# Two deep attention stages rebuilt on a ring of score slots, with shared value projections, softmax sums by a stationary of ones, and an output projection for two heads in columns

### What is the reference?

```
k, v = split(x @ Wkv)            # 64 columns each, shared by 8 heads
q = x @ Wq                        # 8 heads of 64
p = softmax(q @ k.T * 64**-0.5)   # 1024 x 1024 for each batch and head
out = concat_heads(p @ v) @ Wo    # 512 -> 128
```

### What does the change do?

The function `attention_stage` gives way to `deep_attention_stage` in both layers. The jobs are unrolled. Maxima and scores of 1024 columns take turns in a ring of three slots of two banks, with the maxima 11 steps ahead; a step is one tile of 128 rows or keys, eight to a job. One single bank, `work`, serves in turn the projections, the transposed maxima, the value tiles, the sums and the output projections: TensorE waits before each use until the last one has been read. Values of eight heads come from one product of 512 columns per tile of tokens; the copies of rounded queries and keys between partition halves are DMAs; the maxima are reduced over 1024 columns in one instruction. The sums of the probabilities are made by a stationary of ones, so that they stand in columns beside the value products; VectorE takes the reciprocal of 128 x 512 and multiplies; two heads fill 128 partitions and are projected together, and VectorE adds the result in columns, which are transposed into rows at the end of the stage.

```diff
@@ -864,629 +864,393 @@
-def attention_stage(nc, per, name, kind, n_heads, dim, scale, w_o, *, heads=None, weights=None, x_init=True):
...
+def deep_attention_stage(nc, per, name, n_heads, v_heads, scale, w_q, w_k, w_v, w_o, plus_x):
+    D = 64
+    PAIRS, JOBS = n_heads // 2, BATCH * n_heads
+    GROUP = 8
+    V_WIDE = min(v_heads, GROUP) * D
+    BUFS, RING, P_RING = 3, 3, 4
+    N = JOBS * QB
+    LAG = QB + 3
+    ROWS_AT, SPLIT_AT, VALUES_AT, OUT_AT = 1, (3, 4), (5, 6), (0, 2)
+    SAVE_AT, SUMS_AT = 2, 4
+    LAST = N + LAG + QB
+    low, high = slice(0, D), slice(D, P)
...
+        slots = st.ps("slots", [P, RING, 2, HALF])
+        outs = st.ps("outs", [P, HALF])
+        work = st.ps("work", [P, HALF])
...
+        def max_place(m):
+            return m if m < LAG else 2 * m - LAG
+        def score_place(s):
+            return LAG + 2 * s + 1 if s + LAG < N else N + s
...
+            def repeat_highs(n):
+                k = n % BUFS
+                sp.wait_ge(rounded, 4 * (n + 1))
+                sp.dma_start(keys[k][low, :].bitcast(F32), keys[k][high, :].bitcast(F32)).then_inc(keys_in, 16)
+                sp.dma_start(queries_b[k][high, :].bitcast(F32), queries[k][low, :].bitcast(F32)).then_inc(queries_in, 16)
+            def rows_of(n):
+                sp.wait_ge(rows_copied, n + 1)
+                sp.dma_start(queries_b[n % BUFS][0:1, :].bitcast(F32), max_rows[n % 2][:, :]).then_inc(rows_in, 16)
...
+                first = probs[:, (s - 1) % P_RING, :] if i == 1 else prob_sum[n % 2][:, :]
+                nc.gpsimd.tensor_tensor(prob_sum[n % 2][:, :], first, probs[:, s % P_RING, :], ALU.add).then_inc(summed, 1)
...
         @block.tensor
         def _(pe):
+            work_free = None
+            def take_work(read):
+                nonlocal work_free
+                if work_free:
+                    pe.wait_ge(*work_free)
+                work_free = read
...
+                wait_for_slot(pe, max_place(m))
+                for c in range(2):
+                    last = nc.tensor.matmul(slots[:, max_place(m) % RING, c, :], queries[k][:, j * P:(j + 1) * P],
+                                            keys[k][:, half(c)], start=True, stop=True)
+                last.then_inc(max_filled, 1)
...
+                wait_for_slot(pe, score_place(s))
+                at = slots[:, score_place(s) % RING, :, :]
+                for c in range(2):
+                    nc.tensor.matmul(at[:, c, :], keys[k][:, j * P:(j + 1) * P], queries[k][:, half(c)],
+                                     start=True, stop=False)
+                for c in range(2):
+                    last = nc.tensor.matmul(at[:, c, :], keys_b[k][:, j * P:(j + 1) * P], queries_b[k][:, half(c)],
+                                            start=False, stop=True)
+                last.then_inc(scores_filled, 1)
...
+            def value_products(v):
+                n, j = divmod(v, QB)
+                g = n // GROUP
+                pe.wait_ge(exp_done, v + 1)
+                if j == 0:
+                    pe.wait_ge(v_copied, QB * (g + 1))
+                    if n:
+                        pe.wait_ge(saved, n)
+                at = (n % GROUP) * D if V_WIDE > D else 0
+                for c in range(2):
+                    last = nc.tensor.matmul(outs[c * D:(c + 1) * D, :], values[g % 2][:, j, at:at + D],
+                                            probs[:, v % P_RING, half(c)], start=j == 0, stop=j == QB - 1,
+                                            skip_group_check=True)
+                last.then_inc(values_done, 1)
+            def sums(m):
+                take_work((recip_done, m + 1))
+                pe.wait_ge(summed, (QB - 1) * (m + 1))
+                for c in range(2):
+                    last = nc.tensor.matmul(work[c * D:(c + 1) * D, :], ones[:, :], prob_sum[m % 2][:, half(c)],
                                             start=True, stop=True)
+                last.then_inc(sums_done, 1)
+            def turn_max(n):
+                take_work((rows_copied, n + 1))
+                pe.wait_ge(maxed, QB * (n + 1))
+                nc.tensor.transpose(work[0:QB, 0:P], neg_max[n % 2][:, :].bitcast(F32), per.ident[:, :]).then_inc(turned, 1)
+            def project(n, c):
+                b, h = divmod(n, n_heads)
+                take_work((lows_done, 4 * n + 2 * c + 2))
+                nc.tensor.matmul(work[:, :], w_qk[:, h, :, :].rearrange("p a d -> p (a d)"),
+                                 per.x_cols[:, b * SEQ + c * HALF:b * SEQ + (c + 1) * HALF],
+                                 start=True, stop=True).then_inc(projected, 1)
+            def project_values(x):
+                g, t = divmod(x, QB)
+                b, h = divmod(g * GROUP, n_heads)
+                take_work((v_copied, x + 1))
+                wide = w_vs[:, :, :].rearrange("p h d -> p (h d)")
+                at = h * D if v_heads > 1 else 0
+                nc.tensor.matmul(work[:, 0:V_WIDE], per.x_cols[:, b * SEQ + t * P:b * SEQ + (t + 1) * P],
+                                 wide[:, at:at + V_WIDE], start=True, stop=True).then_inc(v_done, 1)
+            def project_out(p, c):
+                take_work((added, 2 * p + c + 1))
+                pe.wait_ge(scaled, 4 * (p + 1))
+                nc.tensor.matmul(work[:, :], w_out[:, p % PAIRS, :], out_pair[p % 2][:, half(c)],
+                                 start=True, stop=True).then_inc(out_done, 1)
...
+                n, i = divmod(step, QB)
+                s = step - LAG
+                if step < N:
+                    max_slot(step)
+                if s >= 0 and s % 2 == 0:
+                    for v in (s - 4, s - 3):
+                        if 0 <= v < N:
+                            value_products(v)
+                if s >= QB and s % QB == SUMS_AT:
+                    sums(s // QB - 1)
+                if 0 <= s < N:
+                    score_slot(s)
+                if i == ROWS_AT and 1 <= n <= JOBS:
+                    turn_max(n - 1)
+                if i in SPLIT_AT and n + 1 < JOBS:
+                    project(n + 1, SPLIT_AT.index(i))
+                for x in value_tiles(step):
+                    project_values(x)
+                if i in OUT_AT and n >= 4 and n % 2 == 0:
+                    project_out((n - 4) // 2, OUT_AT.index(i))
+            for t in range(TILES):
...
+            def round_high(n, c):
+                act.wait_ge(projected, 2 * n + c + 1)
+                k = n % BUFS
+                nc.scalar.activation(queries[k][low, half(c)], work[low, :], ACT.Copy).then_inc(rounded, 1)
+                nc.scalar.activation(keys[k][high, half(c)], work[high, :], ACT.Copy).then_inc(rounded, 1)
...
+            def save(m):
+                act.wait_ge(values_done, QB * (m + 1))
+                if m >= 2:
+                    act.wait_ge(scaled, 2 * (m - 1))
...
+            def take_lows(n, c):
+                k = n % BUFS
+                dve.wait_ge(rounded, 4 * n + 2 * c + 2)
+                nc.vector.tensor_tensor(queries[k][high, half(c)], work[low, :], queries[k][low, half(c)].bitcast(F32),
+                                        ALU.subtract).then_inc(lows_done, 1)
+                nc.vector.tensor_tensor(keys_b[k][high, half(c)], work[high, :], keys[k][high, half(c)].bitcast(F32),
...
+            def scale_out(m):
+                p, e = divmod(m, 2)
+                dve.wait_ge(sums_done, m + 1)
+                if m:
+                    dve.wait_ge(scaled, 2 * m)
+                nc.vector.reciprocal(recip[:, :], work[:, :]).then_inc(recip_done, 1)
+                dve.wait_ge(recip_done, m + 1)
+                dve.wait_ge(saved, m + 1)
+                if p >= 2:
+                    dve.wait_ge(out_done, 2 * (p - 1))
+                for c in range(2):
+                    part = slice(c * D, (c + 1) * D)
+                    nc.vector.tensor_tensor(out_pair[p % 2][e * D:(e + 1) * D, half(c)], out_raw[m % 2][part, :],
+                                            recip[part, :], ALU.mult).then_inc(scaled, 1)
+            def add_out(p, c):
+                dve.wait_ge(out_done, 2 * p + c + 1)
+                b, at = p // PAIRS, (p // PAIRS) * SEQ + c * HALF
+                to = acc_cols[:, at:at + HALF]
+                if p % PAIRS == 0:
+                    nc.vector.tensor_copy(to, work[:, :]).then_inc(added, 1)
                 else:
+                    dve.wait_ge(added, 2 * p + c - 1)
+                    nc.vector.tensor_tensor(to, work[:, :], to, ALU.add).then_inc(added, 1)
...
+                if step < N:
+                    dve.wait_ge(max_filled, step + 1)
+                    if i == 0 and n >= 2:
+                        dve.wait_ge(turned, n - 1)
+                    nc.vector.tensor_reduce(neg_max[n % 2][:, i:i + 1], slots[:, max_place(step) % RING, :, :], AX.XY,
+                                            ALU.max, negate=True).then_inc(maxed, 1)
+                if s >= QB and s % QB == SUMS_AT:
```

(215 more changed lines are left out.)

300 lines of the change are left out of this document (49 added, 251 removed).

### What does the profiler show before the change?

How to read it: one execution, slowest core, us unless ns; L and a number is a source line. 1 busy time by engine, 2 the same in 40 slices (tenths; PEclk the granted TensorE clock), 3 DMA queues, 4 the chain that set the end, 5 groups by cost and what they waited for, 6 DMA issues and landing times. The chain is left out here.

```text
span 3114.5 us, 44436 instructions
## 1 busy us (share of the span) xinstructions
PE 2574.1 (83%) x14549; PEld 1536.6 (49%) x14549; DVE 1684.8 (54%) x3350; ACT 1204.0 (39%) x1930; POOL 1098.8 (35%) x672
## 2 busy tenths in 40 slices
PE   4888885399982752999995796999999999999697
PEld 2333333266661651455553684455555555555344
DVE  6888863365643223566665455566666666665301
ACT  1566671166651221343332221434434444344221
POOL 2000000243433122466664101555555555555200
PEclk7899996686785995899998796999999999999898
DMA  2111100400002460000000000000000000000100
GB/s 48 16 17 17 19 5 5 142 28 24 27 11 67 147 181 21 2 2 2 1 1 2 21 21 15 2 3 1 1 3 1 1 3 1 1 3 1 39 0 14
DMA packets 76815, 71.56 MB, mean 23 GB/s; under 512 B 20715, under 2 KB 64308, under 8 KB 76708
## 3 DMA queue, kind: packets, MB, share of 16 engines
q1 hardware_dynamic: 63060, 52.18, 6.4%
q0 software_dynamic: 4336, 10.44, 1.2%
q10 hardware_dynamic: 9312, 7.54, 0.8%
HBM read 46.31 MB, written 16.78 MB: 20 GB/s over the span
## 5 line engine op out<-in xcount | busy, mean ns | idle before, releaser
L1128 POOL TENSOR_TENSOR L_attn_prob_sum<-L_attn_prob_sum,L_attn_probs 128x1024 f32<-128x1024 f32 x288 | 682.8, 2371 | 268.7 <-ACT L_attn_probs L1354 264.4
L1354 ACT ACTIVATE L_attn_probs<-L_attn_scores 128x1024 f32<-128x1024 f32 x384 | 392.8, 1023 | 625.2 <-PE L_attn_scores L1189 622.0
L1408 DVE TENSOR_REDUCE L_attn_part_max<-L_attn_work 128x1 f32<-128x512 f32 x768 | 521.2, 690 | 193.1 <-PE L_attn_work L1169 188.1
L1206 PE MATMUL L_attn_outs<-L_attn_probs,L_attn_values 128*64 128x512 f32 x1536 | 414.7, 619 | 0.0
L1169 PE MATMUL L_attn_work<-L_attn_keys,L_attn_queries 128*128 128x512 f32 x768 | 347.3, 455 | 38.6 <-DVE L_attn_queries L1402 26.7
L1186 PE MATMUL L_attn_scores<-L_attn_queries,L_attn_keys 128*128 128x512 f32 x768 | 348.9, 454 | 6.9 <-DMA L_attn_queries_b<-L_attn_max_rows 6.3
L811 DVE TENSOR_REDUCE L_attn_part_max<-L_attn_slots 128x2 f32<-128x1024 f32 x256 | 311.2, 1222 | 73.9 <-PE L_attn_slots L616 71.7
L765 ACT ACTIVATE L_attn_probs<-L_attn_slots 128x1024 f32<-128x1024 f32 x256 | 247.6, 1026 | 166.0 <-PE L_attn_slots L616 166.0
L1189 PE MATMUL L_attn_scores<-L_attn_queries_b,L_attn_keys_b 65*128 65x512 f32 x768 | 307.4, 400 | 0.0
L1169 PEld LDWEIGHTS L_attn_work<-L_attn_keys,L_attn_queries 128*128 128x128 f32 x768 | 147.7, 193 | 292.3 <-DVE L_attn_part_max L1408 201.7
L205 POOL MEMSET L_norm_power<- 128x16 f32 x8 | 0.9, 112 | 740.9 <-POOLq L80 737.9
(11 more groups left out here) (304 smaller groups left out, 4116.6 us busy)
## 6 DMA issues: line engine op xcount, KB each, us to landing
L_experts_up<-L_ffn_routed_gate_w SPq DMA_DIRECT2D x48, 128.0 KB
L_experts_up<-L_ffn_routed_up_w SPq DMA_DIRECT2D x48, 128.0 KB
L_experts_down<-L_ffn_routed_down_w SPq DMA_DIRECT2D x48, 128.0 KB
L_attn_keys<-L_stack_k SPq DMA_DIRECT2D x32, 128.0 KB
L_attn_queries<-L_stack_q SPq DMA_DIRECT2D x32, 128.0 KB
L_sorted_x<-L_router_zeros SPq DMA_DIRECT2D x1, 3072.0 KB
L_experts_x_tile<-L_sorted_x ACTq DMA_DIRECT2D x48, 64.0 KB, 2.3
L_sorted_y<-L_experts_y_tile POOLq DMA_DIRECT2D x48, 64.0 KB, 1.9
```

What stands on the lines that cost most here:

```text
L1128: nc.gpsimd.tensor_tensor(prob_sum[b][:, :], probs[:, 0, :] if k == 1 else prob_sum[b][:, :], probs[:, k, :], ALU.add).then_inc(probs_adde ...
L1206: last = nc.tensor.matmul(outs[j * v_width:(j + 1) * v_width, cols], values[b][:, group * g + j, :], probs[:, group * g + j, cols], start= ...
L1354: nc.scalar.activation(probs[:, k, :], scores[:, k % 2, :], ACT.Exp, scale=scale).then_inc(exp_done, 1)
L1408: nc.vector.tensor_reduce(part_max[:, k // 2, k % 2:k % 2 + 1], work[:, bank, :], AX.X, ALU.max).then_inc(work_drained, 1)
```

### How long did it take before?

| | |
|---|---|
| time, median of 3 runs | 3095.26 us (3094.19 to 3102.33) |
| profiled execution, its own time | 3116.04 us |
| span of the profile | 3114.5 us |
| TensorE busy | 2574.1 us (83%) |
| VectorE busy | 1684.8 us (54%) |
| ScalarE busy | 1204.0 us (39%) |
| GpSimd busy | 1098.8 us (35%) |
| third layer's attention, about | 1215 to 1680 us of the span |
| fourth layer's attention, about | 1930 to 2890 us of the span |

### What happened to the run time?

The kernel now needs 6.3% more time.

The kernel became slower: 3290.48 us in the median (3280.3 to 3306.5, 4 runs) against 3094.73 us, a ratio of 1.0633 with a 95% interval of 1.0586 to 1.0679. That is 196 us more, where a gain of 80 was forecast, and beyond the range.

What follows compares the result with a forecast made beforehand. TensorE was taken to bound both attentions. 96 us less work, new waits of 1 to 3 us a job against about 2 us vanishing, and 10 us for filling, draining and final transposes gave 3015 us, between 2945 and 3085.

Steps and rivals of the forecast that it cites:

- What leaves TensorE: TensorE's program in both attentions: 2.3 us less in each of 32 jobs, 1.4 us in each of 16, 96 us on paper.
- wide value tiles: Values in the fourth layer alone: one 512-column product, 1.02 us, replaces 16 instructions, 1.89 us, so 0.9 us a job goes.
- sums by a stationary of ones: Both layers: two products side by side, about 1 us a job, in place of sums interleaved with the output tiles.
- a projection for two heads: Output projection, both layers: half of two projections, 1 us a job; with the sums, 1.4 us less than before.
- work that it took as unchanged: On TensorE: maxima, scores, value products and projections of queries and keys keep their columns.
- the new waits: TensorE waiting on the reciprocal and on the second half of a projection: 1 to 3 us a job.
- the second half of a projection: It must wait for rounding and two subtractions of the first half, some 1.5 us.
- The reciprocal: On VectorE, ahead of the next scores' reduction and the output projection: 512 columns at 5 ns each, near 2.7 us.
- The clock: TensorE's granted clock in both attentions was near full; no slowing of it was priced.
- The 2 us of waits that were to vanish: TensorE, both attentions: a ring of three slots lets it run ahead, saving about 2 us a job.
- The other side: Each of nine or so single-bank uses per job exposes its drain: 5 us a job more, about 3200 us; slower 0.09.

### Why was the prediction wrong?

The main cause: once in each of the 48 jobs VectorE goes through a chain from the sums of the probabilities to the scaled output, a reciprocal of 128 x 512 and two products, and it took 7.9 us. TensorE, which can go on neither to the output projection nor past the next maxima, stood still because of it for 4.8 us a job in the steady part of the fourth attention and 5.1 in that of the third (63.3 us in 12.5 jobs), and then ran at half clock for some microseconds. With the chain cut to 2.1 us, by a plain copy in place of the reciprocal, which leaves the division out, the same kernel took 2967 us: 4.4% less than the kernel before, where the change as made took 6.3% more.

**What leaves TensorE.** The prediction said that wide value tiles, sums by a stationary of ones and a projection for two heads take 2.3 us a job out of the fourth attention and 1.4 us out of the third. The side was right, and the size too small. The lines show the fourth attention, first in the kernel before and then with the short chain (a copy in place of the reciprocal, the products reading PSUM): the first number behind the length of a window is TensorE's busy time, and the number behind the x of L1354 and L1173 counts exponentials from 2200 to 2600 and from 2300 to 2600 us, eight to a job:

```profile
2200.00:2400.00 200.00, 195.50 (x906) 110.56 (x907) 123.17 (x245) 81.44 (x99) 114.27 (x48) 1.00 0.01 2
2400.00:2600.00 200.00, 195.03 (x887) 108.39 (x887) 125.48 (x239) 84.20 (x102) 114.70 (x48) 1.00 0.01 2
L1354 ACT ACTIVATE L_attn_probs<-L_attn_scores 128x1024 f32<-128x1024 f32 x108 | 110.5, 1023 | 187.0 <-PE L_attn_scores L1189 186.6
...
2300.00:2600.00 300.00, 282.67 (x1092) 143.47 (x1092) 182.12 (x201) 133.59 (x162) 197.56 (x84) 1.00 0.08 20
L1173 ACT ACTIVATE L_attn_probs<-L_attn_slots 128x1024 f32<-128x1024 f32 x95 | 97.4, 1025 | 148.4 <-PE L_attn_slots L1042 143.7 <-POOL L_attn_prob_sum L1002 3.3
```

In the fourth TensorE was busy for 28.9 of the 29.6 us of a job, and with the short chain for 23.8 of 25.3: 5.1 us left it. In the third, from 1300 to 1600 us, it was busy for all of the 26.1 us of a job (300 us, 92 exponentials), and with the short chain for 23.7 of 25.0 (284 us, 96 exponentials): 2.4 us left it. In the fourth the groups that the prediction named gave the 2.3 us: the value tiles went from 2.0 to 1.0 us a job, and the output tiles with the sums from 3.4 to 2.1. The rest came out of work that it took as unchanged. With as many instructions a job, the value products went from 8.6 to 7.7 us of busy time, and the maxima and scores, by busy times that overlap, from 20.8 to 17.0. In the new order two products of a kind stand together; whether that is the reason was not tested.

**The waits: the step that failed.** The prediction put the new waits at 1 to 3 us a job against 2 us that vanish, and left the clock as it was. The new waits were 4.8 us for the chain and 1.4 us for the second half of a projection, the latter as estimated (1.5 us). Four terms were mis-sized or missing:

- The reciprocal was put at 2.7 us from its cost at 3 and 16 columns and took 3.36. The size was nearly right, the position was seen, and its length alone is worth 111 us (3078 us with the reciprocal and quick products, 2967 with a copy).
- The two products behind it were left out of the chain, though the next reduction and the output projection stand behind them too. They should be 0.69 us each, and took 2.22 each because they read two operands in SBUF while GpSimd was adding. With one operand in PSUM they took 686 ns, and with GpSimd's additions cut to 8 columns they also took 686 ns; either way the time fell from 1.063 to 0.993 of the kernel before, 4.5 us a job, though the chain shortened by only 3.1; the granted clock in the fourth attention rose from 0.91 to 0.98 as well. The reciprocal has a part in this: it delays the products into the next additions, and with a copy in its place the unedited products took 728 ns.
- The clock was taken as it was before. Behind a wait of 5.5 us TensorE ran for 6 us at a granted 0.55; over the steady stretch of 300 us the grant was 0.91. TensorE's busy time gives an estimate of the cost: 242 us in a stretch of 300 us with 9.2 jobs is 26.4 us a job, and 283 us with 11.9 jobs is 23.8 where the chain is short and the clock 1.00, so about 2.6 us a job. With the 4.8 us this makes 7.4, and a job grew by 32.7 - 25.3 = 7.4 us.
- The 2 us of waits that were to vanish were not there as idle time: TensorE had been idle for 0.7 us a job in the fourth attention and not at all in the third.

Together, for a job of the fourth attention: 5.1 us of work and 0.7 us of idle time went, and 4.8 and 1.4 us of waits and 2.6 us of half clock came, about 3 us more, from 29.6 to 32.7, where the prediction's terms gave 1.3 to 3.3 us less (and 3009 us in their middle, near the 3015 that it stated). The gain that it put too low hid a part of what it had put too low in the waits.

**The other side.** The prediction saw a slower kernel through the single bank, with each of nine uses exposing its drain, and gave about 3200 us. The side was right and the mechanism was not: with all those uses in place, the kernel with the short chain was faster than the one before, and of their waits one, of 1.4 us a job, was left. The cost sat in the one chain on VectorE, which TensorE met in one job at the output projection and in the next at a score slot that the reduction had not yet freed.

The Trainium skill's page "SBUF — State Buffer", section "Who interferes with whom", says that a VectorE instruction with two SBUF inputs contends with a GpSimd instruction that reads SBUF, and that one with at most one SBUF input, outside the two-port modes, does not. The trace agrees: 2222 ns against 686 ns. The Trainium skill's page "VectorE: DVE Perf Modes", section "First, the fixed hardware budget", says that a reciprocal is made by iterative divide operations. That fits a cost per element above that of a copy, and here 128 x 512 took 3357 ns against 692 ns for a copy of the same bank.

### What carries over to other kernels?

When work moves from the busiest engine to one with room, follow the chain that the new instructions form between two instructions of the busy engine, all of it, and see what stands behind them in that engine's order; a share of 56% busy says nothing about it. Keep normalisation narrow where it can be (a reciprocal of three columns took 180 ns), and give a product one operand in PSUM when GpSimd is adding in SBUF: here that edit alone, with all arithmetic in place, turned 6.3% slower into about even (0.6% faster). Price a wait of TensorE at its length and at the half-speed stretch behind it.

### What did the runs show of the hardware?

The wait of VectorE's products for GpSimd's additions shows in the trace not as idle time ahead of the instruction but in its duration: 0.8 us of idle time for 24 products with a mean of 2222 ns, and durations from 684 to 2760 ns among the 96 products of one kernel. A reciprocal cost 3357 ns for 512 columns read from PSUM and 247 ns for 16, so about 6.3 ns a column, against 5 that two short ones had suggested. Shortening one instruction by 2.7 us shortened the two behind it by 1.5 us each, since they then ran mostly ahead of GpSimd's additions.
